# A transformer block on one core: one order of work for all engines against an own order for each, sigmoid against tanh, and the place where the scaled x1 is split in two halves

## The chip, the cores and the metric

The kernel runs on one core of a Trainium2 chip. The metric is the device time of one execution in microseconds (us), as the median of several runs. Five queues work side by side: TensorE (PE in the profile, its weight loads PEld), VectorE (DVE), ScalarE (ACT), GpSimd (POOL), and SyncE (SP), which here only starts DMAs. Each executes its own instructions in the order in which they were written, and waits on semaphores for the others.

## What is computed

The input x has 4 batches of 1024 rows of 256 numbers. Everything is in 4-byte floats.

```python
x = x + layernorm(attention(layernorm(x), Wq, bq, Wk, bk, Wv, bv, Wo, bo))
x = x + layernorm(ffn(layernorm(x), w1, w2, w3))

attention:  16 query heads of 16 columns, 4 key/value heads, rotary embedding on q and k
            (rounded to bf16), causal softmax over 1024 keys, times 256 ** -0.5, then @ Wo + bo
ffn:        q(w) = clip(round(w / (mean(abs(w)) + 1e-8)), -1, 1)      # weights become -1, 0, 1
            hidden = sigmoid(x @ q(w1).T) * (x @ q(w2).T)             # 704 columns
            out    = hidden @ q(w3).T
```

## The kernel before, in words

**Tiles.** The 1024 rows of a batch are 8 blocks of 128 rows (`NT`), or two halves of 512 columns when they are turned (`NC`). The heads are done in 4 groups (`NG`) of 4 query heads that share one key/value head. The hidden 704 columns are padded to 6 tiles of 128, so there are 12 gate tiles (`NK`): 6 for each half.

**Attention, per group.** The softmax subtracts the row's maximum, which is found ahead in a pass of its own: TensorE multiplies queries and keys into a bank of `psA` (`max_unit`, L539, with the causal mask added by L542 on the diagonal), and VectorE reduces the bank to maxima (L900). There are 36 such units for a group, and they are computed one group ahead. When the last is there, VectorE splits the maximum into three bf16 parts beside the queries (`split_max`, L909 to L917), TensorE turns them (`turn_queries_max`, L481) and ScalarE copies them out (L737). Then the scores with the maximum already subtracted come from L560 (48 matmuls of 512 to 128 columns a group, into three banks of `psF`), ScalarE takes the exponential (L748), GpSimd clears the upper triangle of diagonal tiles (L1094), and TensorE multiplies with the values (`values`, L583), whose result ScalarE copies to `oT` (L758). `turn_out` (L593, then the reciprocal at L923) and `normal` (L930) turn it back and divide by the sum. `turn_back` (L602, L763) turns the finished heads once more for the product with Wo.

**Output and second norm, per block.** `times_wo` (L609, then L939), `y_spread` and `y_mean` (L943, L948, and GpSimd's power at L1061 and L1063), `residual` (L953), `add_x` (L961), `x1_spread` and `x1_mean` (L965, L970, and GpSimd again), and `scaled` (L976), which writes the normalised x1 times 2048 to `xs`. The FFN's matmuls are f16, and so `xs` is given to them as a high and a low half: `split_x` lets ScalarE round `xs` to f16 (L770) and GpSimd subtract (L1110), `turn_x1` lets TensorE turn the four f16 tiles of 128x128 (L625), and ScalarE copies all four to `xT` (L775).

**FFN.** `up_gate` and `up_other` (L640, four matmuls each) fill a bank of `psF` each, `gate` takes the sigmoid on ScalarE (L782) and the product on VectorE (L983), `parts` splits the result into two f16 halves on ScalarE (L792) and GpSimd (L1117). `down` multiplies with w3 (L661, 12 matmuls), alternately into `psX` and the last bank of `psA`, `down_mean` is the statistics (L988, L993, L1061, L1063), `finish` the norm (L998) and the residual on GpSimd (L1128), and SP stores the block.

**Batches.** The first three batches are a loop whose body also prepares the next batch: its norm, its projection (`turn_x` L464, L719; `project` L475 and L866 to L876; `rotated` L888), the turned keys (`turn_keys`), the DMAs of the padded keys, and the maxima of its group 0 (`max_next`, `split_next`, `turn_next_max`). The last batch has a body of its own without these.

**The order.** One list of steps is built for all engines by `batch_steps`, from `group_steps` (scores, with values two key tiles behind), `staged`, and `spread`, which weaves one list evenly into another. Each engine walks through this same list (`run`) and does its part of each step. The numbers ahead of it (`GROUP_MAXIMA` to `LAST_PARTS`) say where what is woven in:

```python
        def run(do, b, nxt):
            for name, *args in (LAST if nxt is None else WHOLE):
                if name in do:
                    do[name](b, *args)
```

SP's order is not part of the list, and stays as it is: it loads x of the next batch, x once more for the residual, the padded keys, and stores the blocks.

## Time and profile before

| | |
|---|---|
| median of 3 runs | 903.42 us (901.89 to 903.95) |
| profiled execution | 902.45 us, of which the span from first to last instruction is 900.6 us |
| PE / DVE / ACT / POOL busy | 84% / 71% / 56% / 31% of the span |
| mean granted TensorE clock | 0.953 of full speed |

Shares of busy time are averages over stages in which the engines meet different limits. A matmul's record holds its way through the pipeline too, so a busy PE is not one that could take no more. For a stage the windows are read: its length, and each engine's busy time in it.

### The profile page before, as it was taken

Reading aid. Unit: us, or ns where it says so; the run is one execution under the profiler, and the core shown is the slowest. Engines: PE = TensorE matmul, PEld = TensorE weight load, DVE = VectorE, ACT = ScalarE, POOL = GpSimd, SP = SyncE. Lnnn points to the kernel's source line nnn. Section 1 sums busy time; section 2 is a strip of 40 time slices with the busy share of each in tenths; the row PEclk is TensorE's granted clock in tenths of the full one; section 3 lists DMA queues with packets and bytes.
Section 4 is the critical chain, followed back from the end, with each engine's and each line's share of the span. In section 5 each row is a group of like instructions: output and inputs, shape, how many; then the busy total and the mean of one; then the engine's idle time right before and its main releaser. Section 6 shows DMA issues by size and latency. Waiting matters only on the chain. (4 is left out here: it accounts for less than half of the span.)

```text
span 900.6 us, 16947 instructions
## 1 busy us (share of the span) xinstructions
PE 752.6 (84%) x4742; PEld 350.5 (39%) x4742; DVE 643.8 (71%) x1357; ACT 500.9 (56%) x1070; POOL 276.9 (31%) x473
## 2 busy tenths in 40 slices
PE   3669999987687999987877899998778799998775
PEld 1323334542343334353334343444234433433333
DVE  5997889665785898767477678966578688755454
ACT  4417777654433787674342667756433378776441
POOL 2001221213554112114255222121355511113366
PEclk9778999999899999999989999999989999999969
DMA  5130000010004000001001300001000200000001
GB/s 192 38 103 1 2 1 2 1 36 13 1 13 131 3 1 2 1 8 30 12 1 37 108 2 1 2 1 36 13 1 7 88 1 1 1 1 2 0 1 48
DMA packets 19714, 21.24 MB, mean 24 GB/s; under 512 B 2721, under 2 KB 17313, under 8 KB 19617
## 3 DMA queue, kind: packets, MB, share of 16 engines
q1 hardware_dynamic: 19616, 20.06, 7.3%
q8 instruction: 47, 0.77, 0.4%
q14 instruction: 51, 0.41, 0.2%
HBM read 11.67 MB, written 4.19 MB: 18 GB/s over the span
## 5 line engine op out<-in xcount | busy, mean ns | idle before, releaser
L900 DVE TENSOR_REDUCE pmax<-psA 128x4 f32<-128x512 f32 x576 | 363.5, 683 | 86.8 <-PE psA L542 43.5
L748 ACT ACTIVATE probs<-psF 128x512 f32<-128x512 f32 (+3 forms) x768 | 325.6, 498 | 145.7 <-PE psF L560 141.9
L539 PE MATMUL psA<-kpad,qta 128*128 128x512 bf16 x576 | 225.5, 400 | 29.2 <-DVE pmax L900 23.7
L560 PE MATMUL psF<-qtb,kpad 128*128 128x512 bf16 (+3 forms) x768 | 225.7, 333 | 18.5 <-ACT qtb L737 5.8
L1094 POOL TENSOR_SCALAR_AFFINE_SELECT probs<-probs 128x512 f32<-128x512 f32 x128 | 86.4, 675 | 374.2 <-ACT probs L748 374.2
L560 PEld LDWEIGHTS psF<-qtb,kpad 128*128 128x128 bf16 x768 | 73.2, 98 | 112.0 <-ACT probs L748 51.4
L539 PEld LDWEIGHTS psA<-kpad,qta 128*128 128x128 bf16 x576 | 55.9, 99 | 151.1 <-DVE pmax L900 106.3
L583 PE MATMUL psF<-probs,vones 128*32 128x512 f32 (+3 forms) x1152 | 108.8, 493 | 0.1
L1117 POOL TENSOR_TENSOR probs<-gt,probs 128x512 f16<-128x512 f32 x48 | 55.6, 1159 | 62.2 <-ACT probs L792 62.2
L1063 POOL TENSOR_TENSOR rt<-ve,neghalf 128x1 f32<-128x1 f32 (+1 forms) x104 | 62.0, 596 | 8.7
L1061 POOL TENSOR_SCALAR ve<-mv 128x1 f32<-128x1 f32 (+1 forms) x104 | 20.5, 197 | 135.0 <-DVE mv L948 86.0
L640 PE MATMUL psF<-xT,w2T 128*128 128x512 f16 x192 | 53.7, 406 | 0.0
L640 PE MATMUL psF<-xT,w1T 128*128 128x512 f16 x192 | 51.3, 391 | 2.6 <-ACT xT L775 2.6
L542 PE MATMUL psA<-maskb,identb 128*128 128x512 bf16 x128 | 51.3, 401 | 0.0
L983 DVE SCALAR_TENSOR_TENSOR gt<-psF,sg 128x512 f32<-128x512 f32 x48 | 33.0, 687 | 25.6 <-issue 10.4
L770 ACT ACTIVATE xhl<-xs 128x256 f16<-128x256 f32 x32 | 13.3, 417 | 67.8 <-DVE xs L976 67.6
L782 ACT ACTIVATE sg<-psF 128x512 f32<-128x512 f32 x48 | 28.5, 594 | 39.8 <-PE psF L640 39.7
L583 PEld LDWEIGHTS psF<-probs,vones 128*32 128x32 f32 x1152 | 29.7, 109 | 48.1 <-issue 30.4
L475 PE MATMUL psA<-wqkv,xnT 128*128 128x384 f32 x128 | 47.8, 497 | 0.3 <-ACT xnT L719 0.3
L625 PE MATMUL psA<-identh,xhl 128*128 128x128 f16 x128 | 15.9, 263 | 30.5 <-POOL xhl L1110 30.3
L609 PE MATMUL psX<-wo,o_both 128*128 128x256 f32 x128 | 34.3, 390 | 8.5 <-DVE y L939 4.5
L583 PE MATMUL psF<-probs,vlast 128*32 128x512 f32 (+3 forms) x384 | 40.1, 539 | 0.0
(99 smaller groups left out, 831.7 us busy)
## 6 DMA issues: line engine op xcount, KB each, us to landing
x_pre<-in_L_attn_x SPq DMA_DIRECT2D x8, 512.0 KB, 4.4
kpad<-ktall SPq DMA_DIRECT2D x64, 64.0 KB, 2.0
x_res<-in_L_attn_x SPq DMA_DIRECT2D x4, 1024.0 KB, 8.2
out<-outb SPq DMA_DIRECT2D x32, 128.0 KB, 1.7
probs<-in_L_ffn_w SPq DMA_DIRECT2D x2, 640.0 KB, 7.6
probs<-in_L_ffn_w SPq DMA_DIRECT2D x1, 704.0 KB, 8.2
wqkv<-in_L_attn_Wq SPq DMA_DIRECT2D x1, 256.0 KB, 4.6
wo<-in_L_attn_Wo SPq DMA_DIRECT2D x1, 256.0 KB, 7.8
```

What stands on the lines that cost most here:

```text
L475: mm = nc.tensor.matmul(psA[:, 1 + t % 2, 0:NQKV], xnT[:, t % 2, k * P:(k + 1) * P], wqkv[:, k, :], start=(k == 0), stop=(k == KT - 1))
L539: mm = nc.tensor.matmul(psA[:, bank, :], qta[:, g % 2, qi * P:(qi + 1) * P], kpad[:, g, :, j * P:(j + 1) * P], start=True, stop=(j < qi))
L542: mm = nc.tensor.matmul(psA[:, bank, :].rearrange("p (h k) -> p h k", h=GH), identb[:], maskb[:].rearrange("p (a k) -> p a k", a=1).to_bro ...
L560: nc.tensor.matmul(psF[:, U % S_BANKS, 0:CH - skip], kpad[:, g, h, j * P:(j + 1) * P], qtb[:, g % 2, c * CH + skip:(c + 1) * CH], start=Tr ...
L583: mm = nc.tensor.matmul(psF[HR * h:HR * h + HR, S_BANKS, skip:CH], v, probs[:, Q % RING, h, 0:CH - skip], start=(j == 0), stop=(j == CB * ...
L609: mm = nc.tensor.matmul(psX[:, 0:D], onT[:, k, t * P:(t + 1) * P], wo[:, k, :], start=(k == 0), stop=(k == KT - 1))
L640: mm = nc.tensor.matmul(psF[:, bank + k % 2, :], w[:, kt, ht * P:(ht + 1) * P], xT[:, part * KT + kt, cc * CH:(cc + 1) * CH], start=(n == ...
L748: nc.scalar.activation(probs[:, Q % RING, h, 0:n], psF[:, U % S_BANKS, 0:n], ACT.Exp).then_inc(exp_done, 1)
L900: nc.vector.tensor_reduce(pmax[:, qi, :, j], psA[:, max_bank(g, u, banks)[0], :].rearrange("p (h k) -> p h k", h=GH), AX.X, ALU.max).then_ ...
L1063: nc.gpsimd.tensor_tensor(rt[:, cols], ve[:, cols], neghalf[:, cols], ALU.pow).then_inc(rstd_done, 1)
L1094: nc.gpsimd.affine_select(out=v, in_=v, compare_op=ALU.is_ge, fill=0.0, base=0, pattern=[[0, GH], [1, P]], channel_multiplier=-1).then_inc ...
L1117: nc.gpsimd.tensor_tensor(hT[:, cc, 1, ht, :], gt[:, k % 2, :], hT[:, cc, 0, ht, :], ALU.subtract).then_inc(lo_ready, 1)
```

## The change

1. The builder of the common list is gone. Each engine has its own order, written out with one letter for a step (`KINDS`): s is a score, v values, m a maximum, t turn_out, w times_wo, T turn_x1, l lower, G and O the two products, d down, and so on. There are three strings for each of four engines: the start, the body of the loop (WHOLE), and the last batch (LAST). The n-th letter of a kind is the n-th step of that kind, so steps of one kind keep their sequence.
2. `gate`: sigmoid(a) is 0.5 * (1 + tanh(a / 2)). ScalarE computes tanh, VectorE (1 + tanh) times the other product, and the factor 0.5 * HS / XS goes into the quantised w2 when it is copied at the start.
3. `split_x` is gone on both engines with the tile `xhl`. TensorE turns `xs` itself, two 4-byte tiles of 128x128. ScalarE rounds the turned block from `psA` to the high half in `xT`, and a new step `lower` lets VectorE subtract this from `psA` for the low half.

```diff
-WHOLE, LAST = batch_steps(True), batch_steps(False)
+TENSOR_WHOLE = ordered((
+    "ssmssmmssmmssmsmvmmsmsssQmsmvsmssmmsssmmvvsmmmvsmsmstmmsssmvsmsmmsssmmvmsmsmssvmsmssmmsssvssmmssqssv"
...
-        def run(do, b, nxt):
-
-            for name, *args in (LAST if nxt is None else WHOLE):
+        def run(do, order, b, nxt):
+
+            for name, *args in order:
                 if name in do:
                     do[name](b, *args)
...
             def turn_x1(b, t, nxt):
-                pe.wait_ge(xl_ready, FROM + b * NT + (t + 1))
+                pe.wait_ge(xs_ready, b * NT + (t + 1))
...
-                for part in range(2):
-                    for k in range(KT):
-                        i = part * KT + k
-                        mm = nc.tensor.transpose(psA[:, 2, :].bitcast(F16)[:, i * P:(i + 1) * P],
-                                                 xhl[:, t % 2, part, k * P:(k + 1) * P], identh[:])
+                for k in range(KT):
+                    mm = nc.tensor.transpose(x1_turned(t)[:, k * P:(k + 1) * P],
+                                             xs[:, t % 2, k * P:(k + 1) * P], ident[:])
...
-            def split_x(b, t):
-
-                act.wait_ge(xs_ready, b * NT + (t + 1))
-                act.wait_ge(x2T_mm, FROM + b * NT + max(0, t - 1))
-                nc.scalar.activation(xhl[:, t % 2, 0, :], xs[:, t % 2, :], copy).then_inc(xh_ready, 1)
-
             def turn_x1(b, t):
                 act.wait_ge(x2T_mm, FROM + b * NT + (t + 1))
                 act.wait_ge(up_mm, FROM + b * NK)
-                nc.scalar.activation(xT[:, :, t * P:(t + 1) * P],
-                                     psA[:, 2, :].bitcast(F16)[:, 0:2 * KT * P].rearrange("p (i n) -> p i n", n=P),
-                                     copy).then_inc(x2T_ready, 1)
+                nc.scalar.activation(xT[:, 0:KT, t * P:(t + 1) * P],
+                                     x1_turned(t).rearrange("p (i n) -> p i n", n=P), copy).then_inc(xh_ready, 1)
...
-                nc.scalar.activation(sg[:, k % 2, :], psF[:, k % 2, :], ACT.Sigmoid,
-                                     scale=1.0 / XS).then_inc(sig_done, 1)
+                nc.scalar.activation(sg[:, k % 2, :], psF[:, k % 2, :], ACT.Tanh,
+                                     scale=0.5 / XS).then_inc(sig_done, 1)
...
             def scaled(b, t):
...
-                dve.wait_ge(xl_ready, FROM + b * NT + max(0, t - 1))
+                dve.wait_ge(x2T_mm, FROM + b * NT + max(0, t - 1))
...
+            def lower(b, t):
+                dve.wait_ge(xh_ready, b * NT + (t + 1))
+                dve.wait_ge(up_mm, FROM + b * NK)
+                nc.vector.tensor_tensor(xT[:, KT:2 * KT, t * P:(t + 1) * P],
+                                        x1_turned(t).rearrange("p (i n) -> p i n", n=P),
+                                        xT[:, 0:KT, t * P:(t + 1) * P], ALU.subtract).then_inc(x2T_ready, 1)
...
-                nc.vector.scalar_tensor_tensor(out=gt[:, k % 2, :], in0=psF[:, 2 + k % 2, :], scalar=HS / XS,
-                                               in1=sg[:, k % 2, :], op0=ALU.mult, op1=ALU.mult).then_inc(gate_done, 1)
+                nc.vector.scalar_tensor_tensor(out=gt[:, k % 2, :], in0=sg[:, k % 2, :], scalar=1.0,
+                                               in1=psF[:, 2 + k % 2, :], op0=ALU.add, op1=ALU.mult).then_inc(gate_done, 1)
...
-            def split_x(b, t):
-
-                pool.wait_ge(xh_ready, b * NT + (t + 1))
-                nc.gpsimd.tensor_tensor(xhl[:, t % 2, 1, :], xs[:, t % 2, :], xhl[:, t % 2, 0, :],
-                                        ALU.subtract).then_inc(xl_ready, 1)
```

**Where the order moves.** In the listings, a row is an instruction, its output and its input; ISA and REGISTER_ALU rows are waits and their address arithmetic.

TensorE at the end of the loop's body, before the change: the turn of the next batch's maxima (L481), then `down` of blocks 4 to 7, then the branch to the next batch's first score (L560).

```order
L661 MATMUL psA<-w3T,probs 128x256 x12
L518 ISA
L481 MATMUL psA<-identb,tok 128x128 x8
L653 REGISTER_ALU
L661 MATMUL psX<-w3T,probs 128x256 x12
L661 MATMUL psA<-w3T,probs 128x256 x12
L661 MATMUL psX<-w3T,probs 128x256 x12
L661 MATMUL psA<-w3T,probs 128x256 x12
L352 REGISTER_ALU
L352 COMPARE_AND_BRANCH
L560 MATMUL psF<-qtb,kpad 128x512
```

The same place in the changed kernel, where L427 is the turn, L605 is `down` and L506 the score:

```order
L485 MATMUL psA<-kpad,qta 128x512
L488 MATMUL psA<-maskb,identb 128x512
L597 REGISTER_ALU
L605 MATMUL psX<-w3T,probs 128x256 x12
L605 MATMUL psA<-w3T,probs 128x256 x12
L464 ISA
L427 MATMUL psA<-identb,tok 128x128 x8
L605 MATMUL psX<-w3T,probs 128x256 x12
L605 MATMUL psA<-w3T,probs 128x256 x12
L295 REGISTER_ALU
L295 COMPARE_AND_BRANCH
L506 MATMUL psF<-qtb,kpad 128x512 x3
```

Two of the four products behind the turn now stand ahead of it.

VectorE in the loop's body, where the last scores of a batch are done, before the change: a maximum of the next batch (L900), the reciprocal of `turn_out` (L923), the first product of `gate` (L983), `normal` (L930), the second gate, and block 4 of `times_wo` (L939, L943).

```order
L900 TENSOR_REDUCE pmax<-psA 128x4
L920 REGISTER_ALU
L923 RECIPROCAL rsum<-psX 128x16
L980 ISA
L982 REGISTER_ALU
L983 SCALAR_TENSOR_TENSOR gt<-psF,sg 128x512
L930 TENSOR_TENSOR o_both<-psX,rsum 128x4x64
L980 REGISTER_ALU
L983 SCALAR_TENSOR_TENSOR gt<-psF,sg 128x512
L937 REGISTER_ALU
L939 TENSOR_TENSOR y<-psX,bo_b 128x256
L943 BN_STATS bn<-y 128x6
```

The same place in the changed kernel (L920 is `lower`, L861 the reciprocal, L868 `normal`, L838 a maximum of the next batch, L928 the gate):

```order
L920 TENSOR_TENSOR xT<-psA,xT 128x2x128
L858 REGISTER_ALU
L861 RECIPROCAL rsum<-psX 128x16
L868 TENSOR_TENSOR o_both<-psX,rsum 128x4x64
L835 REGISTER_ALU
L838 TENSOR_REDUCE pmax<-psA 128x4
L835 REGISTER_ALU
L838 TENSOR_REDUCE pmax<-psA 128x4
L835 REGISTER_ALU
L838 TENSOR_REDUCE pmax<-psA 128x4
L925 REGISTER_ALU
L928 SCALAR_TENSOR_TENSOR gt<-sg,psF 128x512
```

`normal` no longer stands behind a gate, and maxima stand where there were none.

TensorE at the seam of groups 2 and 3 in the loop's body, before the change: the turn of group 3's maxima (L481), the rest of group 2's values (L583), the first score of group 3, the first turns of x (L464), and the first projection (L475).

```order
L481 MATMUL psX<-identb,tok 128x128 x8
L571 REGISTER_ALU
L583 MATMUL psF<-probs,vones 32x256 x4
...
L583 MATMUL psF<-probs,vones 32x128 x4
L559 REGISTER_ALU
L560 MATMUL psF<-qtb,kpad 128x512
...
L464 MATMUL psA<-ident,xn 128x128 x2
L559 REGISTER_ALU
L560 MATMUL psF<-qtb,kpad 128x512
L475 MATMUL psA<-wqkv,xnT 128x384 x2
```

In the changed kernel (L410 turns x, L421 projects, L506 is a score, L427 the turn of the maxima):

```order
L410 MATMUL psA<-ident,xn 128x128 x2
L421 MATMUL psA<-wqkv,xnT 128x384 x2
L505 REGISTER_ALU
L506 MATMUL psF<-qtb,kpad 128x128
L505 REGISTER_ALU
L506 MATMUL psF<-qtb,kpad 128x128
L464 ISA
L449 REGISTER_ALU
L427 MATMUL psX<-identb,tok 128x128 x8
```

The first block is projected ahead of the turn. Counted through the body, 146 of its 192 scores stand ahead of the first projection before the change and 166 ahead of the last; in the changed kernel 142 and 156. On VectorE the 36 maxima of the next batch stand 14 ahead of the second half's `turn_out`, none between it and the last `scaled`, and 22 behind; in the changed kernel 11, 8 and 17. On ScalarE, the loop's body has a table load ahead of the first sigmoid and one ahead of the first exponential, and so has the last batch; the changed kernel has one table load in all, at the very start.

## Rows read from the trace of the kernel before

**Rows 1.** The page: busy time and share of each engine

```profile
PE 752.6 (84%) x4742; PEld 350.5 (39%) x4742; DVE 643.8 (71%) x1357; ACT 500.9 (56%) x1070; POOL 276.9 (31%) x473
```

**Rows 2.** Windows: stage from:to, its length, busy us of each engine, PEclk, DMA share, GB/s

```profile
69.30:164.70 95.40, 91.76 (x632) 37.52 (x632) 78.63 (x157) 69.42 (x159) 18.32 (x29) 0.99 0.01 2
164.70:218.00 53.30, 43.94 (x266) 22.55 (x267) 35.09 (x82) 30.53 (x70) 15.00 (x28) 0.97 0.06 16
218.00:245.30 27.30, 19.66 (x102) 9.97 (x101) 17.27 (x41) 10.43 (x19) 13.58 (x25) 0.89 0.04 11
245.30:272.80 27.50, 23.49 (x143) 13.31 (x142) 22.38 (x44) 9.94 (x17) 13.99 (x19) 0.98 0.03 11
272.80:282.70 9.90, 4.55 (x38) 3.30 (x36) 4.48 (x13) 1.28 (x1) 6.17 (x13) 1.00 0.19 60
...
843.00:868.00 25.00, 17.08 (x75) 8.44 (x73) 16.77 (x39) 9.66 (x20) 13.51 (x24) 0.78 0.00 1
868.00:900.60 32.60, 22.74 (x143) 13.69 (x141) 13.05 (x31) 7.34 (x14) 20.80 (x32) 0.92 0.10 33
```

**Rows 3.** Timeline of PE at the first seam of two batches: start, us, instruction

```profile
273.83 1.47 PE L661 MATMUL psA<-w3T,probs 128*128 128x256 f16 x12 [0.90 <-DVE z L998]
...
278.51 1.47 PE L661 MATMUL psA<-w3T,probs 128*128 128x256 f16 x12 [0.91 <-DVE z L998]
282.73 0.39 PE L560 MATMUL psF<-qtb,kpad 128*128 128x512 bf16 x1 [2.75 <-issue]
```

**Rows 4.** Timeline of all engines behind the last scores of batch 0

```profile
216.14 0.39 PE L625 MATMUL psA<-identh,xhl 128*128 128x128 f16 x4
...
220.73 1.28 ACT L782 ACT_TABLE_LOAD   x1
220.77 0.66 PE L593 MATMUL psX<-ident,oT 128*128 128x128 f32 x4 [0.80 <-ACT oT L758]
...
221.46 0.26 DVE L923 RECIPROCAL rsum<-psX 128x16 f32<-128x16 f32 x1 [3.83 <-PE psX L593]
...
222.82 0.69 DVE L983 SCALAR_TENSOR_TENSOR gt<-psF,sg 128x512 f32<-128x512 f32 x1 [1.10 <-ACT sg L782]
...
223.43 0.41 DVE L930 TENSOR_TENSOR o_both<-psX,rsum 128x256 f32<-128x256 f32 x1
```

**Rows 5.** Groups by line, whole span: busy, mean ns, idle before, releasers

```profile
L900 DVE TENSOR_REDUCE pmax<-psA 128x4 f32<-128x512 f32 x576 | 363.5, 683 | 86.8 <-PE psA L542 43.5 <-PE psA L539 37.7 <-issue 5.2
...
L1110 POOL TENSOR_TENSOR xhl<-xs,xhl 128x256 f16<-128x256 f32 x32 | 22.1, 692 | 0.1
L961 DVE TENSOR_TENSOR x<-z,x_res 128x256 f32<-128x256 f32 x32 | 21.1, 661 | 0.3
L775 ACT ACTIVATE xT<-psA 128x512 f16<-128x512 f16 x32 | 19.0, 593 | 15.9 <-PE psA L625 15.3
L625 PE MATMUL psA<-identh,xhl 128*128 128x128 f16 x128 | 15.9, 263 | 30.5 <-POOL xhl L1110 30.3
L939 DVE TENSOR_TENSOR y<-psX,bo_b 128x256 f32<-128x256 f32 x32 | 13.4, 420 | 17.6 <-PE psX L609 17.5
L770 ACT ACTIVATE xhl<-xs 128x256 f16<-128x256 f32 x32 | 13.3, 417 | 67.8 <-DVE xs L976 67.6
L719 ACT ACTIVATE xnT<-psA 128x256 f32<-128x256 f32 x32 | 12.4, 387 | 14.7 <-PE psA L464 14.7
```

**Rows 6.** One line, `scaled`: shortest, median and longest in ns

```profile
L976 DVE TENSOR_SCALAR xs<-x,mv,rt x32: 374/689/754, 201.5 to 863.3; 128x256 f32<-128x256 f32 x32
```

**Rows 7.** Waits in the stretch 164.7 to 218 us: total, times, longest

```profile
DVE qk L866 <- PE psA L475: 7.7, 5, 5.3
```

**Rows 8.** Groups by line: exponential and table loads

```profile
L748 ACT ACTIVATE probs<-psF 128x512 f32<-128x512 f32 (+3 forms) x768 | 325.6, 498 | 145.7 <-PE psF L560 141.9
L748 ACT ACT_TABLE_LOAD x4 | 5.1, 1283 | 10.9 <-PE psF L560 7.5 <-issue 3.4
```

**Rows 9.** Timeline of PE at the end of the last batch

```profile
893.21 1.47 PE L661 MATMUL psA<-w3T,probs 128*128 128x256 f16 x12 [0.82 <-DVE z L998]
```

More of the change, by code:

```diff
@@ L67, in max_bank @@
     return n % A_BANKS, NA + max(0, n - A_BANKS + 1)
-def spread(base, extra, first, last):
-    total, done, n, out = sum(c for c, _ in base), 0, 0, []
-    for cost, step in base:
-        out.append((cost, step))
-        done += cost
-        while n < len(extra) and done >= total * (first + (last - first) * n / len(extra)):
-            out.append((0, extra[n]))
-            n += 1
-    return out + [(0, e) for e in extra[n:]]
-BESIDE = {(g, 9): [("turn_out", g, 0)] for g in range(NG - 1)}
@@ L109, in staged @@
-def staged(blocks, stages):
-    n = len(blocks)
-    return [[(name, blocks[s - lag]) for name, lag in stages if 0 <= s - lag < n]
-            for s in range(n + max(lag for _, lag in stages))]
-PROJECT = sum(staged(range(NT), [("turn_x", 0), ("project", 1), ("rotated", 2)]), [])
-OUT_STAGES = [("split_x", 3), ("residual", 1), ("turn_x1", 4), ("times_wo", 0), ("y_spread", 0), ("add_x", 1),
-              ("y_mean", 0), ("scaled", 2), ("x1_spread", 1), ("x1_mean", 1)]
-def turned_back(b_pair, c):
-    return [[("turn_out", NG - 1, c)], [("normal", NG - 1, c)], [("turn_back", b_pair, c)]]
@@ L194 @@
[L194 to L206 removed]
+KINDS = {"s": "score", "v": "values", "m": "max", "i": "split", "Q": "turn_queries", "q": "turn_queries_max", "k":
[5 rows of a table added]
+         "split_next", "N": "turn_next_max", "o": "total", "z": "quantise", "W": "turn_weights"}
@@ new lines, with ordered @@
+START_STEPS = STEPS | {"max": by_group(NA, 1), "split": [(0,)], "turn_queries_max": [(0,)], "total": [()],
+                       "quantise": numbered(3), "turn_weights": numbered(3 * KT), "centre": numbered(KT + 1)}
+SCALAR_STEPS = {"values": [(g, qd) for g in range(NG) for qd in ENDS]}
+GPSIMD_STEPS = {"score": [(g, qd, GH - 1) for g in range(NG) for qd in DIAGONAL], "project": [(0,)]}
+def ordered(letters, steps, some={}):
+    taken, out = {}, []
+    for c in "".join(letters):
+        n = taken[c] = taken.get(c, -1) + 1
+        out.append((KINDS[c], *(steps | some)[KINDS[c]][n]))
+    return out
@@ L362, in run, with run_start @@
                     do["next"][name](nxt, *args)
-        def run_start(do):
-            for name, *args in START:
+        def run_start(do, order):
+            for name, *args in order:
                 if name in do:
```

186 lines of the change are left out of this document (75 added, 111 removed), and 5 rows, old and new, of the table KINDS.

## The prediction

> **What bounds it now.** I read the page first [rows 1]: TensorE is busy for 84% of the span and VectorE for 71%, so neither alone sets the time. Next the windows, cut where a stage ends [rows 2]. Three kinds of stage show.
>
> Groups 0 to 2 of batch 0 take 95.4 us, 31.8 each. VectorE is busy for 78.6, TensorE's records cover 91.8. This stage is dense: 16.8 us without VectorE work, 5.6 a group, and 3.6 without TensorE's.
>
> From there to the next batch's first score 118.0 us pass (53.3 + 27.3 + 27.5 + 9.9), with VectorE busy for 79.2 (67%) and TensorE for 91.6 (78%). Nothing is full. Here engines wait for each other in chains: statistics on VectorE, a power on GpSimd, back to VectorE, split, turn, copy. In the third and fourth window VectorE rests 10.0 and 5.1 us, and in the last, the seam of two batches, ScalarE works 1.3 of 9.9 us.
>
> The last batch has no next one to fill gaps: in its last two windows, 57.6 us, VectorE is busy for 29.8. TensorE's clock was granted at 0.78 there in the first, against 0.99 in the dense groups [rows 2]. So the time to win lies in waits, three times in some 118 us and once at the end, and a little in twelve dense groups.
>
> **The parts of the change.** The sum is made against the profiled execution's 902.45 us, 0.97 under the median of 903.42.
>
> *The seam of the batches.* The timeline of TensorE [rows 3] shows `down` of blocks 5 and 7 starting 4.68 us apart, so 2.34 us each, though one holds the engine for 1.47: each waits 0.9 for the `finish` two blocks back. The next score starts 282.73, 4.2 us behind the last start, 2.75 of it idle under no name. The order now has two such products behind the turn, not four. At best this brings the score forward by 2 x 2.34 = 4.7; if the two delay the turn as long, nothing. Their work must be done earlier, beside other work whose idle VectorE time is 5.1 us. I take 3.5, three quarters: 3 x 3.5 = **-10.5** (bounds -14 and 0).
>
> *`normal` and the tables.* In the timeline behind the last scores [rows 4] the reciprocal has ended at 221.72. `normal` stands in VectorE's queue behind a gate that waits for the sigmoid, which waits for a table load of 1.28 us, and starts at 223.43. The new order puts it straight behind the reciprocal: 1.7 us sooner for everything that follows, in each of four batches, **-6.8** (bounds -6.8 and 0: the product may then wait for something else, its bank). The other four loads [rows 8] stand at the seam, where ScalarE sleeps anyway: nothing, while the down products cover them. With both products gone from there a load of 1.28 would still fit into the 4.2 us ahead of the score.
>
> The Trainium skill (ScalarE: Activation LUTs, "Table sets: the hidden batching unit") puts tanh into exp's set and sigmoid into another, and gives about 2.7 us for a load. By that price the four loads ahead of the sigmoids would hold back 10.8 us and the sum would come out some 4 us lower. The trace has 1.283 us each, and the row decides.
>
> *The x1 leg.* Per block the means are [rows 5]: rounding 0.417 on ScalarE, subtraction 0.692 on GpSimd, four turns, a copy of 0.593. Now two turns, a copy of about 0.39 (the nearest row copies 128x256 4-byte elements out of PSUM) and `lower`. TensorE's own price stays: four 2-byte turns show 0.39 us, four 4-byte turns 0.66, so two have half of that [rows 4]. `lower` is not in the trace. The nearest row adds a PSUM and an SBUF operand of 128x256 in 0.420; the farther one, with both operands in SBUF, has 0.661 [rows 5]. I take 0.42. The leg falls from 1.70 without the turns to 0.81, and one handoff is gone, so I reckon with 1.0 a block. TensorE waits for GpSimd's subtraction ahead of its turns, 30.3 us in all. Of this I take 12, 32 x 1.0 x 3/8, since most blocks are hidden behind others: **-12** (bounds -30 and 0).
>
> *What VectorE pays.* `lower` adds 32 x 0.42 = 13.4. `scaled` has a shortest run of 0.374 and a median of 0.689 [rows 6], and the long ones lie beside GpSimd's subtraction, which is gone: at least 16 x 0.31 = 5, I take 6. Of the net 7.4 half falls into gaps: **+3.7** (bounds 0 and +16, where `lower` takes 0.661 and nothing is given back). The gate's product has the same operands in another order: nothing.
>
> The Trainium skill (SBUF — State Buffer, "Who interferes with whom") says that a VectorE instruction with two SBUF inputs contends with a GpSimd one that reads SBUF, and that one with at most one such input, outside the two-port modes, does not. By that `lower`, with one operand in PSUM, stays at its 0.42 beside GpSimd; without the rule the 0.661 of the addition would be as good a guess, for 32 x 0.24 = 7.7 us more of VectorE time.
>
> *The projection.* In the second window VectorE waits 7.7 us for projections [rows 7], 5.3 at once when group 3 begins. Now one is done ahead of the turn, and the eighth stands behind 12 scores of group 3, not 22. I take 3 us a batch, **-9** (bounds -23 and 0).
>
> *Maxima in the middle.* Eight maxima now fill the 10.0 us in which VectorE rests, five of them from behind (0.683 each [rows 5], 3.4 us), but two more `down` and their statistics move in there. Net 1 a batch, **-3** (bounds -10 and +3).
>
> *Order inside the groups.* VectorE rests 5.6 us a group. The new strings put values singly and maxima in pairs. Nothing in the trace prices that; a step of an order can cost as well. I take 0.9 a group, twelve times: **-11** (bounds -42 and +6).
>
> *The end.* The last `down` products again start every 2.3 us with 0.82 of waiting [rows 9]; five stand behind the last gate products, not six: **-2.5** (bounds -5 and +1).
>
> GpSimd loses 22 us of subtraction, and ScalarE 32 x (0.417 + 0.593 - 0.387) = 20 plus eight loads; neither bounds anything. SP's queue keeps its order, and the padded keys are asked for a few scores sooner.
>
> Sum: -10.5 - 6.8 - 12 + 3.7 - 9 - 3 - 11 - 2.5 = **-51**. 902.45 - 51 = 851.3, and 852 for the median.
>
> **Rivals.**
>
> *A, the forecast:* 852, between 838 and 868.
>
> *B, the waits only move.* Where one wait goes, the next in the same chain stays: the projection and the groups give nothing (+20), and half of the x1 leg is hidden (+6): 852 + 26 = 878. For it speaks that TensorE's records leave only 3.6 of 95.4 us in the groups; against it, that each engine rests in the other stages.
>
> *C, the orders fit as if drawn to scale.* 2.5 us a group instead of 0.9 (-19), 5 instead of 3 for the projection (-6): 827. For it speaks VectorE's 5.6 us a group; against, that one order serves loops whose DMAs and clock differ each time.
>
> *D, slower: `lower` holds up VectorE.* `lower` waits in VectorE's queue for ScalarE's copy, which stands behind exponentials of 0.5 us each [rows 8]. Behind three of them and the copy VectorE would stand still for 1.9 us a block, 32 times, 61 in all: 852 + 61 = 913. It decides from 1.6 us of standing a block. Against it: ScalarE is only 56% busy, half of the blocks come when no exponential is left, and the letters put `lower` behind other steps.
>
> *E, no change:* B and a part of D together, within 0.2% of before, about what a measurement of this kernel can tell from nothing.
>
> **Chances and range.** A 0.60, B 0.20, C 0.12, D 0.05, E 0.03. The likeliest gives 852. The range reaches down to just under C, 826, and up past B's 878 by 8 of the seam's 10.5, to 886; outside stay D, E and the ends of B and C. Faster by over 0.2% are A, B and C, 0.92; E gives 0.03, D 0.05.
>
> **What would show it.** In the profile after: one table load in all; `normal` right behind the reciprocal; two `down` behind the turn and 5 to 7 us from the turn's copy to the next score, against 10; groups 0 to 2 at about 30.9 us each; from group 3's start to the next batch's first score some 107 instead of 118; `lower` at 0.42 and `scaled` near 0.38; TensorE's wait for the x1 turns, now on VectorE's `scaled`, well under 30 us. VectorE waiting at `lower` over 1 us a block is D; groups still at 31.8 are B. The forecast is wrong if the seam keeps its 10 us, or if the gain comes from the groups and not from what lies between them.

## The result and the profile after

The changed kernel takes **798.78 us** (median of 4 runs, 797.72 to 800.27), and the kernel before, measured beside it, 902.98 (901.89 to 903.95): a ratio of 0.8847 with an interval of 0.8828 to 0.8867. The forecast was 852 with a range down to 826. It is faster, as forecast, but by 104 us, twice as much.

The page of the changed kernel, its busy line and the shares of the chain that ended last:

```profile
PE 724.3 (91%) x4678; PEld 338.9 (42%) x4678; DVE 647.3 (81%) x1389; ACT 480.5 (60%) x1030; POOL 250.5 (31%) x441
...
PE 78%; DVE 10%; issue 5%; ACT 2%; POOL 2%; DMA 1%; SPq 0%; DVEq 0%; POOLq 0%; ACTq 0%
```

VectorE's busy time is nearly that of before, TensorE's is 28 us shorter [rows 1]; the span is 797.6 us, not 900.6. So 75 of the 103 us are idle time of TensorE that is gone, and 28 are busy time. It has 64 records fewer, and the others overlap more or are shorter (those of the products for the maxima have a mean of 389 ns, 400 before), at a mean granted clock of 0.980, 0.953 before. What each of these gives was not separated. TensorE is now busy for 91% of the span and holds 78% of the chain: it is the main bound.

Where did the time come from? The windows of the changed kernel, cut at the same steps as [rows 2] (groups 0 to 2 of batch 0; group 3; the middle; down products; the seam):

```profile
67.20:161.70 94.50, 94.24 (x649) 39.24 (x650) 82.47 (x162) 71.12 (x161) 19.23 (x30) 0.97 0.01 2
161.70:203.00 41.30, 39.37 (x261) 19.83 (x261) 32.40 (x82) 27.84 (x64) 11.24 (x24) 1.00 0.11 27
203.00:225.00 22.00, 19.36 (x91) 9.98 (x90) 21.05 (x52) 8.35 (x17) 10.62 (x21) 1.00 0.01 2
225.00:249.10 24.10, 22.64 (x148) 13.71 (x147) 20.09 (x44) 8.11 (x14) 16.25 (x25) 1.00 0.07 22
249.10:260.00 10.90, 7.59 (x40) 3.51 (x42) 5.84 (x12) 3.94 (x10) 4.93 (x10) 0.84 0.35 108
```

Groups 0 to 2 of batch 0 are 94.5 us against 95.4. Group 3 is where the surprise lies. Its window was 53.3 us with 43.9 of TensorE's work [rows 2], now it is 41.3 with 39.4: TensorE's idle time there went from 9.4 to 1.9. From group 3's start to the next batch's first score (161.7 to 254.41) pass 92.7 us, where 118.0 passed and the forecast had 107. VectorE is busy for 76.3 of these (82%, before 67%), and the granted clock is 1.00 in the three windows from 161.7 to 249.1, where it had been 0.97, 0.89 and 0.98.

The seam, TensorE's timeline of the changed kernel (start, us, instruction):

```profile
247.36 0.62 PE L427 MATMUL psA<-identb,tok 128*128 128x128 bf16 x8 [0.67 <-DVE tok L855]
248.15 1.47 PE L605 MATMUL psX<-w3T,probs 128*128 128x256 f16 x12 [0.17 <-DVE z L943]
249.84 1.47 PE L605 MATMUL psA<-w3T,probs 128*128 128x256 f16 x12 [0.22 <-DVE z L943]
254.41 1.03 PE L506 MATMUL psF<-qtb,kpad 128*128 128x512 bf16 x2 [3.10 <-issue]
```

The copy behind the turn starts at 248.12, and the next score 6.3 us later, against 11.0 (271.76 to 282.73) before; the prediction had put this "10". Two `down`, not four, follow the turn, they wait 0.2 us each instead of 0.9, and what is left is 3.1 us under no name ahead of the loop's first score, as before [rows 3].

Behind the last scores, the timeline of all engines:

```profile
201.29 0.66 PE L539 MATMUL psX<-ident,oT 128*128 128x128 f32 x4 [0.15 <-ACT oT L702]
...
202.03 0.24 DVE L861 RECIPROCAL rsum<-psX 128x16 f32<-128x16 f32 x1
...
202.31 0.42 DVE L868 TENSOR_TENSOR o_both<-psX,rsum 128x256 f32<-128x256 f32 x1
...
203.31 0.60 ACT L719 ACTIVATE sg<-psF 128x512 f32<-128x512 f32 x1 [1.75 <-PE psF L584]
```

`normal` (L868) starts 0.04 us behind the reciprocal's end, where it stood 1.7 us behind it [rows 4], and tanh (L719) has no table load ahead of it. Groups by line, the whole span (busy, mean ns, idle before and what ended it):

```profile
L838 DVE TENSOR_REDUCE pmax<-psA 128x4 f32<-128x512 f32 x576 | 365.6, 683 | 43.7 <-PE psA L485 33.1 <-PE psA L488 7.7
L899 DVE TENSOR_TENSOR x<-z,x_res 128x256 f32<-128x256 f32 x32 | 16.4, 514 | 0.1
L914 DVE TENSOR_SCALAR xs<-x,mv,rt 128x256 f32<-128x256 f32 x32 | 16.3, 511 | 1.7 <-POOL rt L1008 1.4
L804 DVE TENSOR_TENSOR qk<-psA,bqkv 128x320 f32<-128x320 f32 x32 | 15.6, 488 | 8.3 <-PE psA L421 7.8
L569 PE MATMUL psA<-ident,xs 128*128 128x128 f32 x64 | 13.6, 295 | 13.7 <-DVE xT L920 10.3 <-DVE xs L914 3.0
L920 DVE TENSOR_TENSOR xT<-psA,xT 128x256 f16<-128x256 f32 x32 | 13.4, 419 | 3.6 <-ACT xT L713 3.5
L713 ACT ACTIVATE xT<-psA 128x256 f16<-128x256 f32 x32 | 12.4, 387 | 24.8 <-PE psA L569 24.7
L757 ACT ACT_TABLE_LOAD x1 | 1.3, 1283 | 0.9 <-PEq L1107 0.9
```

VectorE's idle time ahead of the maxima is 43.7 us against 86.8 [rows 5]. TensorE waits 13.7 us ahead of the x1 turns (L569), 30.5 before. The forecast put this wait on `scaled`; 10.3 of it end with `lower` (L920), which has to empty the bank of the block before, and 3.0 with `scaled`. `lower` (L920) takes 0.419, and stood still for 3.6 us in all: rival D did not come.

### The profile page after: what moved, and what is told of

Its sections match the earlier page's. It is cut to its first block, busy times and chain, and to the rows that moved or that the text cites. A ratio compares the mean times of both kernels' runs of the same rounds, so it can differ in the third digit from the quotient of the medians.

```text
span 797.6 us, 16772 instructions
## 1 busy us (share of the span) xinstructions
PE 724.3 (91%) x4678; PEld 338.9 (42%) x4678; DVE 647.3 (81%) x1389; ACT 480.5 (60%) x1030; POOL 250.5 (31%) x441
## 4 chain that ended last, share of the span: by engine, by line
PE 78%; DVE 10%; issue 5%; ACT 2%; POOL 2%; DMA 1%; SPq 0%; DVEq 0%; POOLq 0%; ACTq 0%
PE psF L529 17%; PE psF L506 16%; PE psA L485 15%; PE psF L584 8%; PE psA L421 5%; PE psX L555 4%; DVE pmax L838 3%; PE psA L488 3%; PE psX L539 2%; PE psX L605 2%; PE psA L605 2%; PE psX L427 1%; POOL rt L1008 1%; PE psA L410 1%; PE psX L548 1%
## 5 line engine op out<-in xcount | busy, mean ns | idle before, releaser
L838 DVE TENSOR_REDUCE pmax<-psA 128x4 f32<-128x512 f32 x576 | 365.6, 683 | 43.7 <-PE psA L485 33.1
L485 PE MATMUL psA<-kpad,qta 128*128 128x512 bf16 x576 | 200.0, 389 | 8.7 <-DVE pmax L838 4.6
L506 PE MATMUL psF<-qtb,kpad 128*128 128x512 bf16 (+3 forms) x768 | 196.9, 331 | 9.2 <-issue 6.3
L1039 POOL TENSOR_SCALAR_AFFINE_SELECT probs<-probs 128x512 f32<-128x512 f32 x128 | 82.1, 642 | 379.0 <-ACT probs L692 378.9
L506 PEld LDWEIGHTS psF<-qtb,kpad 128*128 128x128 bf16 x768 | 69.4, 98 | 134.7 <-ACT probs L692 75.4
L529 PE MATMUL psF<-probs,vones 128*32 128x512 f32 (+3 forms) x1152 | 117.0, 496 | 0.0
L485 PEld LDWEIGHTS psA<-kpad,qta 128*128 128x128 bf16 x576 | 55.2, 99 | 92.8 <-DVE pmax L838 54.3
L719 ACT ACTIVATE sg<-psF 128x512 f32<-128x512 f32 x48 | 28.1, 593 | 50.7 <-PE psF L584 50.7
L584 PE MATMUL psF<-xT,w2T 128*128 128x512 f16 x192 | 50.2, 384 | 0.0
L421 PE MATMUL psA<-wqkv,xnT 128*128 128x384 f32 x128 | 48.1, 500 | 0.0
L729 ACT ACTIVATE probs<-gt 128x512 f16<-128x512 f32 x48 | 29.6, 625 | 23.9 <-DVE gt L928 23.9
L928 DVE SCALAR_TENSOR_TENSOR gt<-sg,psF 128x512 f32<-128x512 f32 x48 | 32.0, 677 | 14.1 <-PE psF L584 12.6
L529 PEld LDWEIGHTS psF<-probs,vones 128*32 128x32 f32 x1152 | 25.4, 108 | 41.3 <-issue 19.0
L584 PEld LDWEIGHTS psF<-xT,w1T 128*128 128x128 f16 x192 | 18.2, 98 | 24.6 <-issue 4.1
```

Of the source, the lines that this page charges most:

```text
L421: mm = nc.tensor.matmul(psA[:, 1 + t % 2, 0:NQKV], xnT[:, t % 2, k * P:(k + 1) * P], wqkv[:, k, :], start=(k == 0), stop=(k == KT - 1))
L485: mm = nc.tensor.matmul(psA[:, bank, :], qta[:, g % 2, qi * P:(qi + 1) * P], kpad[:, g, :, j * P:(j + 1) * P], start=True, stop=(j < qi))
L506: nc.tensor.matmul(psF[:, U % S_BANKS, 0:CH - skip], kpad[:, g, h, j * P:(j + 1) * P], qtb[:, g % 2, c * CH + skip:(c + 1) * CH], start=Tr ...
L529: mm = nc.tensor.matmul(psF[HR * h:HR * h + HR, S_BANKS, skip:CH], v, probs[:, Q % RING, h, 0:CH - skip], start=(j == 0), stop=(j == CB * ...
L584: mm = nc.tensor.matmul(psF[:, bank + k % 2, :], w[:, kt, ht * P:(ht + 1) * P], xT[:, part * KT + kt, cc * CH:(cc + 1) * CH], start=(n == ...
L838: nc.vector.tensor_reduce(pmax[:, qi, :, j], psA[:, max_bank(g, u, banks)[0], :].rearrange("p (h k) -> p h k", h=GH), AX.X, ALU.max).then_ ...
```

## The experiments

Each ratio is to the kernel before, measured beside it, with its 95% interval; 0.01 is 9 us. Prices in us are differences of two ratios, times 903. All line numbers behind L are of the kernel whose row it is. A kernel that undoes a part of the change is to be held against 0.8847.

**The operations without the orders, then the orders without the operations.** `common_order_new_math` keeps the one list of before, with tanh and the new leg in it:

```diff
-OUT_STAGES = [("split_x", 3), ("residual", 1), ("turn_x1", 4), ("times_wo", 0), ...
-              ("y_mean", 0), ("scaled", 2), ("x1_spread", 1), ("x1_mean", 1)]
+OUT_STAGES = [("residual", 1), ("turn_x1", 4), ("times_wo", 0), ...
+              ("y_mean", 0), ("scaled", 2), ("x1_spread", 1), ("x1_mean", 1), ("lower", 4)]
```

> The changed kernel's operations (tanh, 4-byte turn, split by ScalarE and VectorE), but all engines walk through the one common list of before, with the new step on VectorE put at the end of the stage in which its block is turned. Theory 1 (the orders carry the gain, the operations little): 885 to 898 us. Theory 2 (the shorter x1 leg and the missing table loads carry at least half of the 104 us): 850 us or less. Halfway, near 870, both would be needed.

915.61 us, 1.0124 [1.009, 1.0158]: slower than before, which neither theory had. `common_order_lower_early` turns a block one stage sooner, with `lower` first in its stage (`("lower", 4)` ahead of `("residual", 1)`, and `("turn_x1", 3)`):

> The new operations in the common list again, with the turn one stage earlier (there is no rounding to wait for) and VectorE's new step at the start of the next stage, so that TensorE's next turn finds it done. If the 10 us lost by the first common list came only from where that step stood (TensorE waited 45.8 us for it): 885 to 895 us. If any common list makes the leg through VectorE useless, since VectorE meets ScalarE in step order: 900 or more.

911.48 us, 1.0075 [1.0053, 1.0097], still slower. The x1 turns in the groups of the first and of the second:

```profile
L627 PE MATMUL psA<-ident,xs 128*128 128x128 f32 x64 | 16.8, 354 | 45.8 <-DVE xT L978 45.8
```

```profile
L627 PE MATMUL psA<-ident,xs 128*128 128x128 f32 x64 | 16.3, 345 | 42.2 <-DVE xT L978 26.7 <-DVE xs L972 15.5
```

A turn must wait until `lower` has emptied the bank of the block before. In a common list VectorE comes to `lower` behind other work, and TensorE pays 42 to 46 us instead of the 30.5 of before. The leg that is shorter in instructions loses without an order that fits it.

`common_order_tanh` is the kernel before with tanh alone:

```diff
-                nc.scalar.activation(sg[:, k % 2, :], psF[:, k % 2, :], ACT.Sigmoid,
-                                     scale=1.0 / XS).then_inc(sig_done, 1)
+                nc.scalar.activation(sg[:, k % 2, :], psF[:, k % 2, :], ACT.Tanh,
+                                     scale=0.5 / XS).then_inc(sig_done, 1)
```

> The kernel before with tanh as its only change. In the common order normal stands behind the first gate, which waits for the table load: I expect 4 x 1.28 = 5 us less, 898 us, if the load is on the path there, 903 if the rest of the chain hides it, and 893 if the four loads at the seam count too.

902.16 us, 0.9957 [0.9938, 0.9976]: 4 us. So the leg costs the common list 11 to 15 us by itself. `own_orders_sigmoid` is the changed kernel with the sigmoid and its product as before (the same lines turned round), and so with eight more table loads:

> The changed kernel with sigmoid in place of tanh, and so with eight table loads of 1.28 us. If each of the four loads ahead of the first gate and of the four at the seam is on the path: 799 + 10 = 809 us. If only those ahead of the gate: 804. If ScalarE has slack at both places, as a busy share of 60% allows: 799 to 800.

798.89 us, 0.8838 [0.8805, 0.8872]: nothing. `own_orders_old_math` has the own orders with sigmoid and the old leg; ScalarE's string gets an S ahead of each T, GpSimd's one behind the next X:

```diff
-    "ssssssTssssssssTssTvTgbpgpggTppggTTTpgpgppggppggppN"), STEPS, SCALAR_STEPS)
+    "sssSsssSTssssssssSTssSTvTgbpgSpggSTppggSTSTTpgpgppggppggppN"), STEPS, SCALAR_STEPS)
```

> The own order of each engine, but with the operations of before: sigmoid, rounding on ScalarE and subtraction on GpSimd ahead of four 2-byte turns. Their steps are put into ScalarE's and GpSimd's orders one block ahead of the turn, as before. Theory 1: the orders give most of their gain without the new operations, 805 to 825 us. Theory 2: 850 us or more. If the orders only fit the new leg, so that each block now stalls two queues, it lands between.

841.72 us, 0.9292 [0.9247, 0.9337]. By the ratios the orders are worth 64 us with the old leg, and the leg another 40 with the own orders. Its groups, and ScalarE at one rounding in the timeline:

```profile
L568 PE MATMUL psA<-identh,xhl 128*128 128x128 f16 x128 | 14.8, 249 | 33.6 <-POOL xhl L1053 31.7 <-ACT xT L718 1.7
L919 DVE TENSOR_SCALAR xs<-x,mv,rt 128x256 f32<-128x256 f32 x32 | 19.2, 601 | 21.4 <-POOL rt L1006 20.8
```

```profile
195.52 0.40 DVE L919 TENSOR_SCALAR xs<-x,mv,rt 128x256 f32<-128x256 f32 x1
...
195.96 0.42 ACT L713 ACTIVATE xhl<-xs 128x256 f16<-128x256 f32 x1 [3.13 <-DVE xs L919]
```

ScalarE stands still for 3.1 us at a rounding that came too early in its string, with exponentials queued behind. Is my place for the S the cause? `old_leg_round_later` moves the roundings to later places, in the loop's body all but the first, by one to seven letters, and GpSimd's subtractions with them:

```diff
-    "sssSsssSTssssssssSTssSTvTgbpgSpggSTppggSTSTTpgpgppggppggppN"), STEPS, SCALAR_STEPS)
+    "sssSsssTssssssSssTSssTSvTgbpgpggSTppggSTSTSTpgpgppggppggppN"), STEPS, SCALAR_STEPS)
```

> The own orders with the whole old leg and sigmoid once more, but each rounding put later in ScalarE's order, shortly ahead of its own block's turn, and GpSimd's subtractions later to match. In the first version ScalarE stood 3 us at a rounding whose x1 was not there yet, with exponentials behind it. If that placement was all of the 40 us over the changed kernel: 800 to 810. If the leg's extra visits to two in-order queues cost it wherever they stand: 825 or more.

833.79 us, 0.9212 [0.9196, 0.9228]. 7 us of the 40 were the place (give or take 4, by the two intervals); 33 stay. Is it GpSimd, which in the old leg also computes the powers that VectorE waits for (20.8 us above)? `round_first_subtract_on_vector` leaves GpSimd the change's own string and does the subtraction on VectorE, ahead of the turn:

```diff
+            def lower(b, t):
+                dve.wait_ge(xh_ready, b * NT + (t + 1))
+                nc.vector.tensor_tensor(xhl[:, t % 2, 1, :], xs[:, t % 2, :], xhl[:, t % 2, 0, :],
+                                        ALU.subtract).then_inc(xl_ready, 1)
```

> The own orders with sigmoid and with the leg of before (ScalarE rounds, then a subtraction, then four 2-byte turns and a copy of all four), but the subtraction on VectorE at the place of lower and not on GpSimd, whose queue is the new one. Own orders with the whole old leg took 842. If GpSimd's place in the leg did the harm, since it stood waiting for ScalarE with the next block's power behind it: 800 to 812. If the extra hop through ScalarE ahead of the turn did: 830 or more.

843.97 us, 0.9308 [0.9257, 0.9359]. Its groups:

```profile
L568 PE MATMUL psA<-identh,xhl 128*128 128x128 f16 x128 | 14.4, 243 | 43.3 <-DVE xhl L924 42.2 <-ACT xT L718 0.8
L919 DVE TENSOR_SCALAR xs<-x,mv,rt 128x256 f32<-128x256 f32 x32 | 17.1, 535 | 20.4 <-POOL rt L1011 19.3
```

Its roundings stand where `own_orders_old_math` has them, so it is to be held against that one, and it takes the same within the intervals: with the early roundings nothing is won by taking the subtraction off GpSimd. This does not clear GpSimd. In both of these kernels VectorE waits some 17 us ahead of `scaled` (six times, 5.1 us at most) for powers that stand in GpSimd's queue right behind a clearing of a triangle, and that clearing waits for an exponential of ScalarE. With the later roundings the wait is as long, 20.6 us, but 18.3 of it are for powers that stand right behind a subtraction, seventeen times, as here in `old_leg_round_later`:

```profile
219.85 0.67 POOL L1053 TENSOR_TENSOR xhl<-xs,xhl 128x256 f16<-128x256 f32 x1 [0.99 <-ACT xhl L713]
...
220.87 0.54 POOL L1006 TENSOR_TENSOR rt<-ve,neghalf 128x1 f32<-128x1 f32 x1
...
221.45 0.41 DVE L919 TENSOR_SCALAR xs<-x,mv,rt 128x256 f32<-128x256 f32 x1 [1.45 <-POOL rt L1006]
```

The changed kernel has 1.7 us of this wait, the kernel before 7.9. What costs is thus the chain ahead of the turn: VectorE, ScalarE, an engine for the subtraction, then TensorE, each an in-order queue that the block enters, with GpSimd's powers behind its subtractions as one part of it. From the end of `scaled` to the turn a block needs a mean of 0.50 us in the changed kernel, 1.89 with the later roundings, 3.00 before. Which link costs how much was not separated. One rival stands untested: all three kernels with the old leg keep TensorE's order of the changed kernel, which was written for the short chain. None turns the blocks later. So 33 us is the price of the old leg in this order; an order made for it might cost less.

**The seam.** `seam_four_downs` puts four `down` behind the turn again:

```diff
-    "...dMMdMMddNdd"), STEPS)
+    "...dMMdMMNdddd"), STEPS)
...
-    "...dDMMdfDMMfdDIdfDf"
+    "...dDMMdfDMMIfdDdfDf"
```

> The changed kernel with the turn of the next maxima ahead of four products with w3 and not two, and the split of the maxima moved ahead of the same two statistics on VectorE: the seam as before, all else new. The term in the prediction was 3.5 us a seam: 799 + 10.5 = 809.5. At 2.34 us a product, fully on the path: 813. If the two only trade places with idle time: 799.

810.7 us, 0.8965 [0.8935, 0.8995]: 10.7 us over the change. At the first seam TensorE now waits 3.01 us for VectorE's split ahead of the turn, where it waits 0.67 in the changed kernel, so part of the price lies ahead of the turn and not behind it.

**The groups and the cut.** `old_groups_new_rest` has the letters of the common list in groups 0 to 2 and up to the turn of group 3 (`"smsmsmsmsmssmsmsss..."` for TensorE), the change's from there:

> The changed kernel, where every engine does the steps of groups 0 to 2 (scores, values, maxima, splits, the statistics of the next x) in the sequence of before, and all other steps behind them in its new sequence. The step of projecting ahead of the seam to group 3 is lost with it. By the two traces the groups changed little (94.5 against 95.4 us in batch 0), so theory 1 (the gain lies between the groups) gives 808 to 818 us. Theory 2 (each group gains through what it hands over early): 840 or more.

823.35 us, 0.9092 [0.907, 0.9114], 22 us over the change. `new_groups_old_rest` is the reverse, with the new operations:

> The complement: groups 0 to 2 in the new sequences of each engine, all else in the common one with the earlier lower. Theory 1: 865 to 885 us. Theory 2: 840 or less.

902.33 us, 0.9967 [0.9937, 0.9997]: without the rest of the order the groups and the new operations together bring next to nothing. Against `common_order_lower_early`, which has the same operations, the groups bring 10 us here too. `cut_at_group_3` starts no turn or projection of the next batch before group 3, as the common list does:

```diff
-...msvsssEvssEPssq" "vvvEPEPEssPEssP...
+...msvsssvssssqvvv" "EEPEPEPEssPEssP...
```

> The changed kernel with every engine's steps of groups 0 to 2 ahead of all its others, each part in its new sequence: only what overlaps across the seam to group 3 is undone, which is mostly the first turns of x and the first projection. The kernel with old groups and new rest was 24 us over the changed one and contains this cut. If the cut is worth 1 to 3 us a batch: 802 to 808, and the new sequences inside the groups are worth the other 15 to 21. If the projection is what counts: 815 or more.

810.21 us, 0.8938 [0.8918, 0.8958]: 8.2 us. The groups without the cut are then 22.1 - 8.2 = 13.9. The cut also moves two steps of values in the last batch, which has nothing to project.

**The middle.** `normal_late` puts `normal` behind the gate product again (VectorE's `tnMMMg` to `tMMMgn`, `tng` to `tgn` in the last batch, and TensorE's first `turn_back` two letters later):

> The changed kernel with the second half's normal behind three maxima and the first gate on VectorE in the loop (2.7 us later), and behind the first gate in the last batch (0.7), TensorE's second product moved ahead of the turn that needs it. The prediction had this step fully on the path. If it is: 799 + 3 x 2.7 + 0.7 = 808. If the chain behind it has slack: 799 to 802.

808.78 us, 0.8913 [0.8893, 0.8933]: 6 us. `no_maxima_in_middle` moves nine maxima of the next batch from between the last turned heads and the last x1 turn to behind it, on TensorE and VectorE alike:

```diff
-    "MclMMltnMMMgMwMyZMwryaZwxyrZgXawrxyacZggxrXXalxcMXclMclMlggMM...
+    "MclMMltngwyZwryaZwxyrZgXawrxyacZggxrXXalxcXclcllMMMMMMMMMggMM...
```

> The changed kernel with the nine maxima of the next batch that stand between the last turn_out and the last turn of x1 put behind that turn, on TensorE and VectorE alike. The prediction gave the move of maxima 1 us a batch: 802. If each of the nine (0.68 us on VectorE) was free in the middle and now costs its time: 799 + 3 x 6.1 = 817.

817.62 us, 0.9031 [0.9005, 0.9057]: 16.6 us. TensorE's idle time ahead of the products for the maxima (L485) goes from 8.7 to 16.7 us, most of it ended by VectorE. VectorE's wait for the up products between the last score and the next first one, 0.6 us in the changed kernel, is now its longest:

```profile
DVE gt L928 <- PE psF L584: 4.5, 3, 1.9
```

**Is it the engines' different sequences?** The change's engines do not only have other orders than before, they have them in another sequence from each other. `shared_steps_aligned` brings ScalarE wholly, in the steps that it shares with TensorE, and VectorE's maxima, gates and `down` statistics, into TensorE's sequence; `scalar_aligned` and `vector_aligned` do one each:

```diff
-"MclMMltnMMMgMwMyZMwryaZwxyrZgXawrxyacZggxrXXalxcMXclMclMlggMMggMMMdMdDgDMM...
+"MclMMltnMMMgMwMyZMwryaZwxyrZMXawrxyacZggxrXXalxcgXclMclglgMMMggMdMMdMDgDMM...
```

> In the changed kernel, ScalarE takes the steps that it shares with TensorE in exactly TensorE's sequence (27 pairs of the loop's body and 15 of the last batch stand the other way round now), and VectorE does so for the next batch's maxima, the gates and the down products. If the gain comes from each engine having its own order: well over 799, 820 or more. If it comes from one better sequence, in which the engines differ in few pairs: 799 to 806.

> Only ScalarE's half of the aligned kernel (which took 17 us more than the changed one, as ratios): exponentials, turns and copies in TensorE's sequence. If ScalarE's own order carries it: 812 to 816. If VectorE's does: 799 to 803.

> VectorE's half of the aligned kernel: the next maxima, gates and down products in TensorE's sequence. If VectorE's own order carries the 17 us: 812 to 816. If ScalarE's does: 799 to 803.

In the order of these three: 819.5 us, 0.9031 [0.9009, 0.9052]; 802.03 us, 0.8857 [0.8843, 0.8872]; 816.66 us, 0.9018 [0.9002, 0.9035]. ScalarE's own sequence is worth 1 us, within the interval. VectorE's is worth 15.5: a few maxima, gates and statistics that it takes in another sequence than TensorE has for their products. The loss is nearly all in stretch B of the table below: 62.2 us in `vector_aligned`, 56.2 in the changed kernel.

**Do the single prices add up?** `four_undone_together` puts back four `down` behind the turn, the maxima of the middle, the cut and the late `normal`:

> The change with four of its orders put back at once: four down products behind the turn, the nine maxima of the middle behind the x1 leg, the cut at group 3, normal behind the gate's product. Alone they cost 10.7, 16.6, 8.2 and 6 us. If the savings are separate, they add up: 41.5 us, 840 us, a ratio near 0.931. If one and the same slack is counted several times, it costs less, 15 to 30 us, 815 to 829 us (0.903 to 0.918). If each helps the others to fit, more than 50 us, over 849 us (0.940). It tells how the 104 us may be split at all.

851.11 us, 0.9426 [0.9394, 0.9458]: 52.3 us over the change. By the ratios the single prices sum to 10.7 + 16.6 + 8.2 + 6.0 = 41.5, and 52.3 is past the 50 that was set ahead for orders that help each other. Each price carries 2.5 to 3.2 us of its interval, and the changed kernel's own enters the sum four times, so that 10.8 us of difference stand against some 7.5. By the spans of the profiled executions it is 47.7 against 50.8. By the plain medians, without the kernel before, which took 903.0 to 906.9 us beside these runs, it is 52.1 against 52.3, and each single price is 1 to 4 us higher. So the prices add up or to somewhat more, which the runs leave open; no slack was counted twice.

Where each loses, by the timelines of batch 0 (in us; A from ScalarE's copy of group 3's turned maxima to the start of the last score, B from there to the next batch's first score, C the last batch from the copy for its group 3 to the end):

| kernel | A | B | C |
|---|---|---|---|
| before | 53.0 | 66.1 | 97.1 |
| the change | 37.5 | 56.2 | 86.9 |
| seam_four_downs | 37.6 | 60.4 | 86.9 |
| no_maxima_in_middle | 37.7 | 62.4 | 87.1 |
| normal_late | 37.4 | 59.1 | 88.6 |
| cut_at_group_3 | 42.1 | 56.4 | 89.3 |
| four_undone_together | 42.0 | 72.6 | 90.8 |
| old_leg_round_later | 39.8 | 61.6 | 96.3 |
| own_orders_old_math | 43.2 | 62.8 | 93.4 |
| new_groups_old_rest | 57.3 | 69.2 | 98.9 |
| common_order_new_math | 56.2 | 68.4 | 99.1 |

A and B occur three times, C once. Over all batches A fell by 47.2 us, B by 29.3 and C by 10.2: 86.7 of the 103.0 by which the span is shorter. Of the other 16.3, groups 0 to 2 of the four batches hold 14.2, and 2.1 lie ahead of them.

## Why the prediction was wrong, point by point

**The seam: right in size.** 10.5 forecast, 10.7 measured, and 6.3 us to the next score where it said 5 to 7.

**The projection: right in size.** 9 against 8.2. VectorE's idle time ahead of `qk` fell from 26.6 to 8.3 us, and is 20.4 with the cut. In the table the cut costs 4.6 us in A, and 2.4 once in C, where nothing is projected: so somewhat less than 8.2 belongs to the projection.

**The groups: the right size.** 11 against 13.9. Batch 0 shows only 0.9 us, since its group 2 now also holds the first turns of x and the first projection: groups 1 and 2 take 29.1 and 32.8 us in the changed kernel and 31.8 each with the old letters. With the cut, which takes these steps out of the groups, groups 0 to 2 of batch 0 take 92.0 us, 30.7 each where "30.9 each" was forecast, and 95.7 with the old letters.

**`normal`: right in size, as far as it was tried; the tables not.** The term had 6.8 for a step that comes 1.7 us sooner in each batch, all of it on the path. `normal_late` holds it back by another delay, 8.8 us in all by its expectation, and costs 6.0 by the ratios and 10.0 by the plain medians, so whether all of it is on the path stays open. Tables were priced inside that delay: the eight loads cost 4 us in the common list, where the forecast gave the four ahead of the sigmoids their 1.28 each, and nothing in the own orders.

The Trainium skill (ScalarE: Activation LUTs, "Table sets: the hidden batching unit") gives about 2.7 us for a load. The rows before and after have 1.283, and by `own_orders_sigmoid` eight of them are free here.

**The x1 leg: the first step that failed.** The term was 12 less 3.7 for VectorE, 8.3; the runs have 33 (or 40 with the roundings placed as I first had them). The step is "Of this I take 12, 32 x 1.0 x 3/8, since most blocks are hidden behind others", and with it "neither bounds anything" of GpSimd and ScalarE. The leg was priced as so many instructions that become shorter. In the new orders it is worth the places in queues that it no longer needs: a rounding ahead of each turn either makes ScalarE stand (3.13 us in the row above) or comes late and TensorE waits (33.6 to 43.3 us of idle time ahead of the turns in the three kernels, 13.7 now), and a subtraction ahead of a power makes VectorE wait. TensorE's own wait for GpSimd, 30.3 us, was taken for the most there was to win. With the old leg A is 2.3 us longer, B 5.4 and C 9.4. By the two profiles the span of `old_leg_round_later` is 34.8 us longer: TensorE's idle time is 25.9 more, of which 25.0 are ahead of the turns, and its busy time 8.9 more (733.2 against 724.3), at a mean granted clock of 0.959 against 0.980. So a quarter is no wait of TensorE, but products whose records are longer or overlap less. And the sign depends on the order: in the common list the same leg costs 11 to 15 us.

**Maxima in the middle: the second.** "Net 1 a batch", 3 us, against 16.6. I set 3.4 us of moved maxima against the `down` that also move in, and did not ask what fills VectorE while it waits for the up products. The runs show that the maxima do: nine of them take 6.1 us of VectorE (0.683 each), and moved away they cost 5.5 us a batch. In the third window VectorE is now busy for 21.05 of 22.0 us; before it was 17.27 of 27.3 [rows 2].

**VectorE's own sequence** had no term. `vector_aligned` shows 15.5 us. It loses them in the same stretch B in which the maxima of the middle, `normal` and the seam lose theirs; how much of it lies inside these terms was not tried.

**`scaled`:** forecast "near 0.38". It came so in the common list (a mean of 0.406 in `common_order_new_math`), not in the own orders; shortest, median and longest of the changed kernel:

```profile
L914 DVE TENSOR_SCALAR xs<-x,mv,rt x32: 379/412/1232, 192.2 to 762.8; 128x256 f32<-128x256 f32 x32
```

The median fell from 0.689 [rows 6] to 0.412, the mean is still 0.511. `lower` at 0.419 is as estimated, so VectorE's busy time rose by 3.5 us, from 643.8 to 647.3.

**The end** had 2.5 for the `down` products; C is 10.2 shorter. The last ones still wait, as the timeline of TensorE shows, so the gain is ahead of them:

```profile
784.97 1.47 PE L605 MATMUL psX<-w3T,probs 128*128 128x256 f16 x12 [1.41 <-POOL probs L1056]
...
789.42 1.47 PE L605 MATMUL psX<-w3T,probs 128*128 128x256 f16 x12 [1.42 <-DVE z L943]
```

By the table 9.4 of these 10.2 are gone again with the old leg (C of `old_leg_round_later`).

**The sum.** Measured terms: leg 33, middle 16.6, groups 13.9, seam 10.7, cut 8.2, normal 6.0, in all 88 of 104. 16 us stay unassigned. Such prices hold in the changed kernel alone: the same new leg costs 11 to 15 us in the common list and gives 33 here, and four orders together may be worth more than one by one, so the 104 us can't be split in one way only. Candidates for the rest are VectorE's sequence, the end's own order, and the clock: its mean rose from 0.953 to 0.980, 2.8% of some 750 us of TensorE's work, an estimate of 21 us that would also lie inside the terms above. It has little part in what the orders gain with the old leg: the profiled execution of `own_orders_old_math` is 58.3 us shorter by its span, at 0.953. Rival C, "the orders fit as if drawn to scale", was the nearest of the rivals with 827, but named the groups and the projection, whose sizes came out near the forecast.

## What to carry over

Price a handoff by what stands behind it in each in-order queue it enters, not by the time of its instructions: the same shorter chain cost 11 to 15 us in one order and gave 33 in another (against an old chain for which no order of its own was tried), so a new operation tried without the order that serves it can tell the wrong sign. And look for independent work, like the maxima, to put where engines wait in chains: it was worth five times what I had reckoned from VectorE's idle time.

## What the runs showed of the hardware

- Eight loads of ScalarE's tables, 1.283 us each, cost 4 us of 903 in one order and nothing in the other.
- The same instruction has other durations in other orders: `add_x`, both operands in SBUF, has a mean of 0.661 us before, 0.514 in the changed kernel and 0.443 in `own_orders_old_math`, though GpSimd's subtraction is still there in the last; `scaled` has 0.573, 0.511 and 0.601. It hangs on what GpSimd does at that moment, not on whether it subtracts somewhere: by the timelines `scaled` takes a mean of 0.38 us beside the first, short step of the power in the kernel before, and 0.75 beside the subtraction `split_x` (16 of 32). In the changed kernel it takes 0.40 beside nothing and 1.12 beside the subtraction of `parts` (4 of 32). `lower`, with an operand in PSUM, has 0.419 or 0.420 in both orders.
- At each of the two seams where the loop branches back, TensorE stands under no name ahead of the next batch's first product: 3.1 and 3.2 us in the changed kernel, 2.75 and 2.3 before, and 2.3 to 3.6 in the traces of all runs, whichever products precede it. At the third seam, where it goes on into the last batch without branching back, it stands for at most 0.05 us in every one of them. The pause goes with the branch back; what happens in it no trace shows.
- Two 4-byte turns of 128x128 hold TensorE for 0.41 us, as four 2-byte ones held it for 0.39 [rows 4].
